# A perceiver block: the last state-space group and the experts in one part, denominators in f16 parts, decay ramps in f32

## The edit

Denominators: GpSimd's last addition of a unit is written twice, once in f16 and once in f32, and a third operation subtracts the two into a low f16 part; the product with ones is made with the two f16 parts, and stands later in a unit. Ramps: `ag`, `upto_h` and `R` are f32, and `decay` is one f32 product in place of two f16 products. The output weights `woh` and `wol` have two buffers each. The state space and the experts are one function. Its last group has a body of its own on each engine; the group's output tiles go to four banks, each tile has its own mean square and power, and norm, logits, routing, expert product, addition and store follow tile by tile. The logits are read in PSUM.

```diff
-        psum_p = sb("psum_p", [P, 2, QC], F32)
+        psum_p = sb("psum_p", [P, QC], F32)
+        psum_hl = sb("psum_hl", [P, 2, QC], F16)
+        ones_h = sb("ones_h", [P, P], F16)
...
             wait(eng, sum_ok, 5 * u + 4)
-            wait(eng, den_ok, u - 1)
-            eng.tensor_tensor(psum_p[:, s % 2, :], T[:, 0, :], T[:, 2, :], ALU.add).then_inc(sum_ok, 1)
+            wait(eng, den_ok, u)
+            eng.tensor_tensor(psum_hl[:, 0, :], T[:, 0, :], T[:, 2, :], ALU.add).then_inc(part_ok, 1)
+            eng.tensor_tensor(psum_p[:, :], T[:, 0, :], T[:, 2, :], ALU.add).then_inc(sum_ok, 1)
+
+            wait(eng, sum_ok, 5 * (u + 1))
+            wait(eng, part_ok, 2 * u + 1)
+            eng.tensor_tensor(psum_hl[:, 1, :], psum_p[:, :], psum_hl[:, 0, :], ALU.subtract).then_inc(part_ok, 1)
...
-                pe.matmul(pO[s % 2][:, 1, :], ones[:, :], psum_p[:, s % 2, :], start=True, stop=True).then_inc(den_ok, 1)
+                wait(pe, part_ok, 2 * (U * b + s + 1))
+                pe.matmul(pO[s % 2][:, 1, :], ones_h[:, :], psum_hl[:, 0, :], start=True, stop=False)
+                pe.matmul(pO[s % 2][:, 1, :], ones_h[:, :], psum_hl[:, 1, :], start=False, stop=True).then_inc(den_ok, 1)
 
...
 
                     scores(b, s, 0)
+                    vals_earlier(2)
+                    scores(b, s, 1)
                     if before(b, s, 2):
                         denominators(*before(b, s, 2))
-                    vals_earlier(2)
-                    scores(b, s, 1)
...
-        woh = sb("m_woh", [P, GCH, HID], F16)
-        wol = sb("m_wol", [P, GCH, HID], F16)
+        woh = sb("m_woh", [P, 2, GCH, HID], F16)
+        wol = sb("m_wol", [P, 2, GCH, HID], F16)
...
+        ag = sb("m_ag", [P, TT, GH])
+        upto_h = sb("m_upto", [P, TOK])
         half = sb("m_half", [P, TT])
         cv = sb("m_cv", [P, 2, ND])
...
-        R = sb("m_R", [P, 2, 2 * GH, TOK], F16)
+        R = sb("m_R", [P, 2, GH, TOK])
...
+        L = G - 1
+        out_bank = (pO, pI[1], pI[2], pI[0])
+        lg_bank = (pD, pY)
...
+        def loop(eng, body, last):
 
             body(0, 0)
             body(1, 1)
             with eng.Fori(2, G - 3, 2) as g:
                 body(g, 0)
                 body(g + 1, 1)
-            for g in range(G - 2, G + 2):
-                body(g, g % 2)
+            body(G - 2, (G - 2) % 2)
+            last(L, L % 2)
...
+            sp.dma_start(bw[:, :], bwT).then_inc(x_in, 16)
+            for t in range(TT):
+                sp.wait_ge(x_add, t + 1)
+                sp.dma_start(out[t * P:(t + 1) * P, :], x1[:, t, :]).then_inc(x_stored, 16)
+            sp.wait_ge(x_stored, 16 * TT)
...
-                pool.tensor_tensor(R[:, t % 2, :, :], upto_h[:, :].unsqueeze(1).to_broadcast([P, 2 * GH, TOK]),
-                                   ag[:, 2 * t:2 * t + 2, :].rearrange("p x h -> p (x h)").unsqueeze(2).to_broadcast([P, 2 * GH, TOK]),
+                pool.tensor_tensor(R[:, t % 2, :, :], upto_h[:, :].unsqueeze(1).to_broadcast([P, GH, TOK]),
+                                   ag[:, t, :].unsqueeze(2).to_broadcast([P, GH, TOK]),
                                    ALU.mult).then_inc(r_ok, 1)
...
+            def tile_power(g, t):
+                wait(pool, msn, g + t + 1)
+                wait(pool, acc, TT * (g + 1))
+                pool.tensor_tensor(rs[:, t:t + 1], rsm[:, t:t + 1], half[:, 0:1], ALU.pow).then_inc(rsy, 1)
...
+            def last(g, par):
+
...
+                low(g, 0)
+                join_squares(g, 1)
+                tile_power(g, 0)
+                low(g, 1)
+                join_squares(g, 2)
+                tile_power(g, 1)
+                low(g, 2)
+                join_squares(g, 3)
+                tile_power(g, 2)
+                low(g, 3)
+                tile_power(g, 3)
+            loop(pool, body, last)
 
         @block.tensor
...
+            def out_tile(g, par, t, bank=pO):
                 wait(pe, ylo, TT * g + t + 1)
                 if t == 0:
                     wait(pe, wC_lo, g + 1)
-                wait(pe, acc, TT * (g + 1) + t)
+                if bank is pO:
+                    wait(pe, acc, TT * (g + 1) + t)
+                else:
+                    wait(pe, conv, CONV * (g + 1))
                 for j in range(GCH):
-                    mm = split3(pe, pO[:, :], (yh[:, t, j, :], yl[:, t, j, :]), (woh[:, j, :], wol[:, j, :]), j == 0, j == GCH - 1)
+                    mm = split3(pe, bank[:, :], (yh[:, t, j, :], yl[:, t, j, :]), (woh[:, par, j, :], wol[:, par, j, :]), j == 0, j == GCH - 1)
...
-                pe.matmul(pD[:, :], after_h[:, :], R[:, t % 2, 0:GH, :], start=True, stop=False)
-                pe.matmul(pD[:, :], after_h[:, :], R[:, t % 2, GH:, :], start=False, stop=True).then_inc(d_ok, 1)
+                pe.matmul(pD[:, :], after[:, :], R[:, t % 2, :, :], start=True, stop=True).then_inc(d_ok, 1)
...
                 pe.matmul(pS[:, t:t + 1], sqb[:, t % 2, 0, :], ones[:, 0:1], start=True, stop=True).then_inc(ssm, 1)
+
+            def turn_normed(t):
+                wait(pe, x_xn, t + 1)
+                if t == 0:
+                    pe.wait_ge(dx, TT * G)
+                wait(pe, x_hT, t)
+                for k in range(KC):
+                    mm = pe.transpose(pX[:, k * P:(k + 1) * P], fxn[:, t, k * P:(k + 1) * P], ident[:, :])
+                mm.then_inc(x_turn, 1)
+
+            def logits(t):
+
+                wait(pe, x_hT, t + 1)
+                if t == 0:
+                    pe.wait_ge(x_in, 32)
+                    pe.wait_ge(e_ok, TT * G)
+                if t == 1:
+                    pe.wait_ge(yev, TT * G)
+                wait(pe, x_wT, t - 1)
+                for k in range(KC):
+                    mm = pe.matmul(lg_bank[t % 2][:, 0:NL], hT[:, k, t * P:(t + 1) * P], ra[:, k, :], start=k == 0, stop=k == KC - 1)
+                mm.then_inc(x_lg, 1)
+
+            def turn_weighted(t):
+                wait(pe, x_w, t + 1)
+                pe.transpose(lg_bank[t % 2][:, 256:256 + P], fw[:, t, :], ident[:, :]).then_inc(x_wt, 1)
+
+            def expert_out(t):
+                wait(pe, x_wT, t + 1)
+                pe.wait_ge(acc, TT * G + t + 1)
+                pe.matmul(out_bank[t][:, :], fwT[:, t, :], bw[:, :], start=True, stop=True).then_inc(x_out, 1)
 
...
+                squares(g - 1, 2)
+                squares(g - 1, 3)
+                turn_x(g, 0)
+                out_tile(g - 1, 1 - par, 0)
+                decay(g, 1)
+                keys_by_queries(g, 0)
+                turn_x(g, 1)
+                out_tile(g - 1, 1 - par, 1)
+                keys_by_queries(g, 1)
+                decay(g, 2)
+                out_tile(g - 1, 1 - par, 2)
+                keys_by_queries(g, 2)
+                outputs(g, 0)
+                turn_x(g, 2)
+                keys_by_queries(g, 3)
+                out_tile(g - 1, 1 - par, 3)
+                outputs(g, 1)
+                squares(g, 0)
+                decay(g, 3)
+                outputs(g, 2)
+                turn_x(g, 3)
+                out_tile(g, par, 0, out_bank[0])
+                squares(g, 1)
+                outputs(g, 3)
+                out_tile(g, par, 1, out_bank[1])
+                squares(g, 2)
+                out_tile(g, par, 2, out_bank[2])
+                squares(g, 3)
+                turn_normed(0)
+                out_tile(g, par, 3, out_bank[3])
+                turn_normed(1)
+                logits(0)
+                turn_normed(2)
+                logits(1)
+                turn_weighted(0)
+                logits(2)
+                turn_weighted(1)
+                turn_normed(3)
+                expert_out(0)
+                logits(3)
+                turn_weighted(2)
+                expert_out(1)
+                turn_weighted(3)
+                expert_out(2)
+                expert_out(3)
+            loop(pe, body, last)
...
 
-            def split_C(g):
+            def split_C(g, par):
                 wait(act, wC_in, 16 * (g + 1))
-                wait(act, op, TT * g)
+                wait(act, op, TT * (g - 1))
                 wait(act, nwc, g + 1)
                 for j in range(GCH):
-                    i = act.activation(woh[:, j, :], wost[:, j, :], ACT.Copy, scale=parN[:, j:j + 1])
+                    i = act.activation(woh[:, par, j, :], wost[:, j, :], ACT.Copy, scale=parN[:, j:j + 1])
...
+            def root_table():
+                act.activation(fsd[:, 0:1], eps[:, 0:1], ACT.Sqrt).then_inc(x_std, 1)
+
+            def deviation(t):
+                wait(act, x_mom, 2 * t + 2)
+                if t == 0:
+                    act.wait_ge(x_std, 1)
+                act.activation(fsd[:, t:t + 1], fmv[:, t, 1:2], ACT.Sqrt, bias=eps[:, 0:1]).then_inc(x_std, 1)
+
+            def normed_turned(t):
+                wait(act, x_turn, t + 1)
+                act.activation(hT[:, :, t * P:(t + 1) * P], pX[:, :].rearrange("p (k c) -> p k c", k=KC), ACT.Copy).then_inc(x_hT, 1)
```

(248 more changed lines are left out.)

141 lines of the change are left out of this document (30 added, 111 removed).

## What the kernel has to compute

```python
def _L0_xattn_ref(h, ctx, attention_mask, wq, wk, wv, wo, q_norm_w, k_norm_w):   # 32 query heads, 8 kv heads of 128
    q = rmsnorm((h @ wq.T).reshape(B, Q, 32, 128).transpose(0, 2, 1, 3), q_norm_w)
    k = rmsnorm((ctx @ wk.T)..., k_norm_w); v = (ctx @ wv.T)...                # each repeated 4 times
    scores = jnp.einsum('bhqd,bhkd->bhqk', q, k) * scale + attention_mask
    attn = jax.nn.softmax(scores.astype(jnp.float32), axis=-1)
    return jnp.einsum('bhqk,bhkd->bhqd', attn, v)... @ wo.T
...
proj = jnp.einsum('bld,pd->blp', hidden_states, in_proj_w)                     # state space: 8 groups of 8 heads of 64
xBC = silu(causal convolution of 4 taps over proj's x, B, C)
dt_p = jax.nn.softplus(dt + dt_bias); dA = jnp.exp(dt_p * -jnp.exp(A_log))
state = state * dA_t[..., None, None] + dtx_t[..., None] * B_t[:, :, None, :]  # for each token
y_t = jnp.einsum('bhpn,bhn->bhp', state, C_t)
y = y + x * D[None, None, :, None]
yn = yg * lax.rsqrt(mean(yg * yg) + EPS) * norm_weight * silu(gate)            # mean over one group
out = jnp.einsum('bli,di->bld', yn, out_proj_w)
...
logits = jnp.einsum('bsd,ed->bse', x, route_w)                                 # experts: 8 of rank 16, the best one
topk_v, topk_idx = jax.lax.top_k(logits, 1)
wh = (jax.nn.one_hot(topk_idx[..., 0], E) * topk_v)[..., None] * jnp.einsum('bsd,erd->bser', x, A)
out = jnp.einsum('bser,eor->bso', wh, Bw)
...
x = x + xattn(layernorm(x), ctx); x = x + state_space(layernorm(x)); x = x + experts(layernorm(x))
```

## Where the time went without the edit

| | before |
|---|---|
| median of 3 runs | 2515.25 us (2512.28 to 2515.44) |
| the profiled execution | 2513.25 us, span 2511.6 us |
| busy: PE / DVE / ACT / POOL | 2388.5 (95%) / 1972.7 (79%) / 1271.2 (51%) / 1509.2 (60%) us |
| state space, 2120 to 2160 us: PE / DVE / POOL busy | 38.43 / 34.19 / 15.46 us |
| 2440 to 2450 us: PE / DVE busy, granted clock | 6.04 / 6.54 us, 1.00 |
| 2450 to 2460 us | 3.66 / 9.18 us, 0.51 |
| 2460 to 2470 us | 5.31 / 2.06 us, 0.64 |
| 2470 to 2480 us | 7.62 / 1.97 us, 1.00 |
| 2480 to 2490 us | 4.00 / 8.09 us, 0.71 |
| 2490 to 2512 us | 12.18 / 6.37 us, 0.81 |
| last output tiles added to x1 (L1777), start | 2468.47, 2472.16, 2475.84, 2479.53 us |
| attention, GpSimd's last addition of a unit (L192), mean | 729 ns, 54 in 400 to 1900 us |
| GpSimd idle behind it, unit at 1497 us, before rk (L656) | 1.42 us |

### Profiler output for the unedited kernel

How to read it: one execution, slowest core, us unless ns; L and a number is a source line. 1 busy time by engine, 2 the same in 40 slices (tenths; PEclk the granted TensorE clock), 3 DMA queues, 4 the chain that set the end, 5 groups by cost and what they waited for, 6 DMA issues and landing times. The chain is left out here.

```text
span 2511.6 us, 48325 instructions
## 1 busy us (share of the span) xinstructions
PE 2388.5 (95%) x18380; PEld 1737.6 (69%) x18380; DVE 1972.7 (79%) x2658; ACT 1271.2 (51%) x2054; POOL 1509.2 (60%) x927
## 2 busy tenths in 40 slices
PE   7999999999999999999999999999996978999995
PEld 4468877887787778877877788878875434544543
DVE  6758878887887788878878888787777548899984
ACT  6844455445544554455445544554453435565650
POOL 0137777776777777777777777777775003354432
PEclk9999999999999999999999999999998989999997
DMA  6510100000100000001000001000000921122100
GB/s 220 168 51 25 32 17 27 25 25 25 31 25 26 25 27 25 25 25 31 25 26 24 26 18 32 25 22 11 10 5 25 291 85 59 60 100 75 59 18 26
DMA packets 101091, 117.67 MB, mean 47 GB/s; under 512 B 8190, under 2 KB 70782, under 8 KB 100862
## 3 DMA queue, kind: packets, MB, share of 16 engines
q1 hardware_dynamic: 98846, 107.25, 13.4%
q0 software_dynamic: 2016, 7.34, 1.1%
HBM read 96.74 MB, written 17.83 MB: 46 GB/s over the span
## 5 line engine op out<-in xcount | busy, mean ns | idle before, releaser
L176 POOL TENSOR_TENSOR p_l<-S,p_h 128x1792 f16<-128x1792 f32 x126 | 422.5, 3353 | 286.4 <-ACT p_h L444 286.4
L550 DVE SCALAR_TENSOR_TENSOR S<-pS,rk,mask 128x256 f32<-128x256 f32 x832 | 359.7, 477 | 138.0 <-PE pS L244 131.2
L244 PE MATMUL pF<-w_h,ctx_h 128*128 128x256 f16 (+1 forms) x1664 | 453.8, 273 | 0.0
L244 PE MATMUL pF<-w_h,ctx_l 128*128 128x256 f16 (+1 forms) x1664 | 453.7, 273 | 0.0
L244 PE MATMUL pF<-w_l,ctx_h 128*128 128x256 f16 (+1 forms) x1664 | 453.7, 273 | 0.0
L560 DVE TENSOR_REDUCE mx<-S 128x256 f32<-128x3328 f32 x64 | 382.5, 5977 | 2.2
L244 PE MATMUL pF<-ctx_h,w_h 128*128 128x400 f16 (+1 forms) x1024 | 341.3, 333 | 3.5 <-PEq L790 3.5
L244 PE MATMUL pF<-ctx_l,w_h 128*128 128x400 f16 (+1 forms) x1024 | 341.3, 333 | 0.0
L244 PE MATMUL pF<-ctx_h,w_l 128*128 128x400 f16 (+1 forms) x1024 | 340.5, 333 | 0.0
L426 ACT ACTIVATE v_h<-pF 128x512 f16<-128x512 f32 (+1 forms) x224 | 126.7, 566 | 403.2 <-PE pF L244 403.2
L650 POOL TENSOR_TENSOR sq_l<-sq_f,sq_h 128x400 f16<-128x400 f32 (+1 forms) x256 | 242.4, 947 | 64.4 <-ACT sq_h L418 64.4
(11 more groups left out here) (256 smaller groups left out, 5508.9 us busy)
## 6 DMA issues: line engine op xcount, KB each, us to landing
ctx_p<-ctxT_dram SPq DMA_DIRECT2D x42, 458.0 KB, 3.5
s_wst<-winG_dram SPq DMA_DIRECT2D x8, 1536.0 KB, 7.2
q_wst<-wqT_dram SPq DMA_DIRECT2D x8, 1024.0 KB, 8.0
o_scratch<-o_st SPq DMA_DIRECT2D x32, 256.0 KB, 2.4
p_ost<-o_scratch SPq DMA_DIRECT2D x16, 512.0 KB, 6.7
p_wst<-woT_dram SPq DMA_DIRECT2D x16, 512.0 KB, 7.6
s_wst<-winG_dram SPq DMA_DIRECT2D x8, 1024.0 KB, 5.2
m_wost<-woutG_dram SPq DMA_DIRECT2D x8, 1024.0 KB, 5.2
```

Of the source, the lines that this page charges most:

```text
L176: eng.tensor_tensor(p_l[:, s % 2, t0:t1, :], S[:, s % 2, t0:t1, :], p_h[:, s % 2, t0:t1, :], ALU.subtract).then_inc(pl_ok, 1)
L244: mm = pe.matmul(out, x, y, start=first and j == 0, stop=final and j == 2)
L550: ins = dve.scalar_tensor_tensor(out=S[:, s % 2, t, :].rearrange("p (r q) -> p r q", r=REP), in0=bank[:, t % 2, :].rearrange("p (r q) -> p ...
```

## Measured

The edit saved 2.2% of the run time.

| | before | after |
|---|---|---|
| median | 2515.35 us (4 runs, 2512.28 to 2518.2) | 2459.97 us (4 runs, 2459.46 to 2460.73) |
| ratio | | 0.978, 95% interval 0.9763 to 0.9797 |
| span of the profiled execution | 2511.6 us | 2459.1 us |

The account below looks back on a forecast made before the run. TensorE was taken to bound the attention, with TensorE busy 38 of 40 us in the state space, and VectorE to bound the end; -13.5 + 11 - 25 = -27.5 us gave 2488 us, range 2478 to 2501.

Parts of the forecast that it names:

- The end, forecast -25 us: Last group and experts: output tiles run as soon as their y is there; the end comes near 2487, 25 us earlier.
- VectorE had 34 us of work after 2440 and now bounds this part: Last group and experts: with VectorE's waits, the last group's tile 3 is added near 2475 us.
- The other piece: Behind tile 3: the whole chain of experts, about 9 us of operations, and some 3 us of store.
- at a partly halved clock: Experts before the change: 5.4 us of products at this clock, within 30.8 us in series.
- The groups, forecast +11 us: State space: decay as one f32 product costs +0.43 us, 32 times, +13.8 us; with shorter waits, +11 us kept.
- I keep +11 us: State space: the sum kept from decay's +13.8 us, after the ramp's and the weight split's shorter waits.
- the 4.6 us of waits for the ramp itself: State space: TensorE waited 4.6 us on GpSimd's ramp, which now writes half the elements.
- The forecast's other candidate: State space: ScalarE's split of the output weights no longer waits for the previous group; no size of its own given.
- The attention, forecast -13.5 us: Attention, where TensorE never waits: denominators fall from 0.43 to 0.21 us, 64 times, -13.5 us.
- The rival, GpSimd's additional operations delay the scores: about 2523 us: Attention: two additional GpSimd operations delay rk and scores, 32 us; state space at +14 us; any slower kernel had chance 0.04.
- its 0.5 us of delay a unit: Attention, in the rival: two operations of 0.73 us against 1.4 us idle delay rk 0.5 us in each of 64 units.

## Review

### Why the prediction was wrong

The direction was right and the size was half of what was measured: 27.5 us forecast, 55.4 us measured. The main cause of the 55 us is the end of the kernel, from the last input product of the state space to the last store: 85.0 us before, 48.4 us after, 36.6 us less. With the experts alone taken out into a part of their own again the end took 66.1 us, so that the new body of the last group gives 18.9 us of it and the experts done tile by tile behind it 17.7 us (14.6 us by the medians of whole runs). The other two parts are small: the denominators alone made the kernel before 10.3 us faster, and the f32 ramps are worth 6.7 us.

**The end, forecast -25 us, measured -36.6.** The step that failed is "VectorE had 34 us of work after 2440 and now bounds this part", from which the last group's tile 3 was put near 2475, 48.4 us behind the last input product (2426.6). It was added 34.4 us behind it (2445.1 against 2410.7), 14 us sooner. The 34 us were a sum over the wrong stretch: they hold VectorE's work in the experts, 14.5 us after 2480 us, and after the change 8.5 us of VectorE's work still came behind tile 3's addition. Up to 2480 us VectorE had 6.54 + 9.18 + 2.06 + 1.97 = 19.8 us. That it "now bounds this part" did not hold either, though it was close. Between the last input product and tile 3's addition VectorE was busy 32.1 us of the 34.4 and TensorE 33.5; with the experts apart VectorE had 3.5 us less to do there, and tile 3 was added 34.1 us behind the last input product, 0.3 us sooner. TensorE bounds the last group: from 2430 to 2440 us it is busy 10.00 of 10 us, and from 2431 us the chain of waits runs through TensorE alone until tile 3 is added. The other piece was sized well: the experts' chain for the last tile and the store were forecast at 9 + 3 us and took 10.8 + 2.4.

How the last group gains: before, TensorE waited for four squares in turn and made the four output tiles only behind the last of them; after, each tile's squares, power and output product are made while the next tile is still being built. Separate banks for the four tiles are little of that: with one bank again the kernel took 2462.6 us, 2.6 us more, and its end 2.0 us more. One more piece was not separated. With one buffer, VectorE's share of splitting the last group's output weights came directly ahead of tile 3's y (4.48 us from 2454.82), while TensorE waited for squares; with two buffers it is done by 2418.5 us, ahead of all four tiles. How the 18.9 us divide between this and the order by tiles is open.

**The clock, not in the sum.** In the last 85 us before the change the granted clock was down to 0.5 for 30.8 us, after stretches in which TensorE had waited (busy 3.66 of 10 us from 2450, at a mean clock of 0.51). It was noted in the forecast (products "at a partly halved clock") and not priced. With TensorE kept busy by 86 idle products in those waits, the kernel before took 2508.6 us, 6.0 us less (95% interval 2.3 to 7.0), and in the trace its end took 80.4 us, 4.6 us less. After the change the waits are gone and the granted clock is 1.00 in every stretch from 2410 us on. The Trainium skill, "TensorE: Matmul & The Clock Gate", section "What's actually happening", says that the throttled clock is the default and that activity releases it; the trace agrees. That about 5 us of the 36.6 are the clock's is an estimate from these figures, and the idle products did not remove all of the half clock (the mean was 0.89 in the experts).

**The groups, forecast +11 us, measured -5.5.** The cost was right: decay went from two f16 products of 0.21 us to one f32 product of two records of 0.43 us, 13.8 us for 32. What was wrong is "I keep +11 us", the credit for shorter waits. GpSimd writes a ramp in 1.20 us and no longer in 2.08, and what stands behind the ramps on GpSimd, the sums of squares and the low parts of y, comes earlier with it. TensorE's idle time in the groups went from 24.5 to 11.8 us (374.2 - 349.7 and 368.7 - 356.9), and its busy time rose by only 7.1 us, as the half clock in them became shorter (mean 0.97 before, 0.99 after). Only the 4.6 us of waits for the ramp itself had been looked at; the 9.5 us for the squares, which stand behind the ramps in GpSimd's queue, had not. With f16 ramps and the two f16 products put back the part took 374.0 us, as before, and the kernel 2466.7 us. The forecast's other candidate, that ScalarE no longer waits to split the output weights, is worth nothing there: with that wait put back the kernel took 2459.3 us.

VectorE's operations changed with the ramps too. Its gating product of two tensors in SBUF took 1.20 us before, 0.93 us with f32 ramps and 1.25 us with f16 ramps put back, while its taps, which read one operand from PSUM, stayed at 0.73 to 0.74 us. The Trainium skill, "SBUF — State Buffer", section "SBUF: two separate sides", says that GpSimd and a VectorE operation with two SBUF inputs take a shared port pair in turn, whole instructions at a time; these numbers agree. Whether, and how much of, the 6.7 us goes this way was not separated.

**The attention, forecast -13.5 us, measured -10.3 alone and -10.4 in the trace.** The mechanism was right: two f16 products of one record of 273 ns each took the place of one f32 product of two records of 380 ns, and TensorE waits for neither. The 3.1 us that are missing are no more than the spread of this part: in the traces of six kernels with this same attention it ended 9.0 to 15.0 us sooner than before (2043.4 to 2037.4 against 2052.4 us), and the forecast lies between. The half clock is a large piece of the spread. Up to the first input product it lasted 52.8 us before the change and 56.0 us after, 3.4 us of them behind a wait in the middle of the attention. The kernel with the experts apart had 52.9 us of it, and there the part was 12.8 us shorter; in the kernel with the wait of the weight split put back, with 46.0 us of it, the part was 15.0 us shorter. One real loss is seen: at the attention's end TensorE waits 4.0 us for the last sums, which have two more operations, in place of 2.6 us.

**The rival, GpSimd's additional operations delay the scores: about 2523 us.** It did not happen, and its 0.5 us of delay a unit had no row behind it: two operations of 0.73 us are 1.46 us, 0.04 us more than the 1.42 us of idle time. VectorE's idle time for rk, over all 64 units, rose from 2.6 to 5.5 us, and the denominators alone made the kernel 10.3 us faster.

### What to carry to other kernels

- When the end of a kernel is a chain over all tiles, cut the work before the cut point from the work behind it for each engine before naming the one that will bound. An engine's busy time over the whole end counts work that depends on what is being timed.
- A queue's wait can be cured by whatever is shortened ahead of it in that queue. Before pricing a faster operation by the wait for its own result, add up the waits for everything that stands behind it on the same engine.
- Where TensorE waits long enough that the rows show 0.5 of the clock, price the work in that stretch at both levels: overlap gives the wait and the clock back together.

### What the runs showed of the hardware

- Idle products made a kernel faster. 86 products of 512 columns into an unread bank, in waits that were there already, raised the mean granted clock from 0.75 to 1.00 in 34 us and made the kernel faster, by 6.0 us in the medians (ratio 0.9982, 0.9972 to 0.9991) and 4.6 us in the traces' ends.
- A wait of about 2 us in a busy stretch can be followed by the half clock. In the middle of the attention TensorE waits once for VectorE's v_l. After the change (timeline of TensorE, with the idle time ahead in brackets) and in the stretch around it:

```profile
1254.31 0.28 PE L251 MATMUL pS<-qh,k_h 128*128 128x256 f16 x1 [2.32 <-DVE v_l L540]
```

```profile
1245.00:1265.00 20.00, 17.68 (x147) 13.83 (x145) 10.59 (x18) 7.28 (x9) 12.05 (x9) 0.91 0.02 5
```

  The half clock, 3.4 us of it, followed this wait after the change and in three of the experiments (waits of 2.06, 2.32, 2.34 and 2.36 us). It did not follow 1.75 us in the kernel before, nor 1.79 and 2.18 us in two other experiments. The length of the wait alone does not decide it: 2.06 us was followed, 2.18 us was not. By an estimate, half of 3.4 us where TensorE is what bounds, the same code can gain or lose 1.7 us by this.
- On GpSimd the element count set the ramp's time, not the bytes: 1024 f16 elements took 2.08 us (1.89 at the least), 512 f32 elements 1.20 us (1.04 at the least). Both write the same number of bytes. Two f16 parts for one f32 number thus nearly doubled its time.
